# Edge messages of a graph network: summing per source node by plain scatters into ranked bins and one-hot matmuls, in place of scatter-adds into four tables

**Trace summary.** One profiled execution on the slowest core, in us unless ns is written; L12 is line 12 of the kernel. 1 busy time (PEld: TensorE's weight loads), 2 busy tenths in 40 slices (PEclk: granted clock), 3 DMA queues, 4 the chain that ended last, 5 costly groups with the idle time before them and its releaser, 6 DMA issues. The chain is left out here.

```text
span 8383.1 us, 150731 instructions
## 1 busy us (share of the span) xinstructions
PE 7102.0 (85%) x39192; PEld 5229.0 (62%) x39416; DVE 4583.8 (55%) x16340; ACT 3004.3 (36%) x6076; POOL 5821.8 (69%) x4866
## 2 busy tenths in 40 slices
PE   5888888888898899899898898968888877888883
PEld 4777777777777788788787786633333343333332
DVE  5777777767777633333333333355555546666663
ACT  2222222222222222222222222456655656666663
POOL 5788877777877788888888886245555655665653
PEclk6777777767767766676767766689999979999995
DMA  4333333323333322222222222211111111111111
GB/s 123 34 34 34 34 34 33 33 32 33 34 33 34 32 27 27 27 27 27 27 27 27 27 27 38 85 34 19 18 19 19 19 42 32 19 19 19 19 19 49
DMA packets 652815, 271.90 MB, mean 32 GB/s; under 512 B 544598, under 2 KB 600314, under 8 KB 652360
## 3 DMA queue, kind: packets, MB, share of 16 engines
q0 software_dynamic: 325280, 163.91, 18.5%
q1 hardware_dynamic: 326500, 105.06, 5.8%
q10 hardware_dynamic: 900, 1.60, 0.1%
HBM read 189.59 MB, written 80.61 MB: 32 GB/s over the span
## 5 line engine op out<-in xcount | busy, mean ns | idle before, releaser
L652 POOL DMA_INDIRECT future<-sbuf,sidx x1564 | 2525.1, 1615 | 551.2 <-issue 456.5
L1445 ACT CAST dense<-bank 128x512 bf16<-128x512 f32 x2744 | 1549.4, 587 | 981.3 <-PE bank L1456 689.3
L638 POOL DMA_INDIRECT gbuf<-in_x_dram,gidx x1564 | 1542.5, 986 | 482.1 <-issue 464.4
L1379 DVE TENSOR_SCALAR at_dst<-iota,metaf 128x512 bf16<-128x512 f16 x2758 | 912.2, 361 | 660.6 <-PE bank L1456 478.8
L1469 PE MATMUL bank<-dense,wide 128*128 128x512 bf16 x2688 | 1044.3, 388 | 251.0 <-ACT dense L1445 160.4
L1344 POOL DMA_INDIRECT gb<-x,nidx x728 | 772.8, 1061 | 584.9 <-DVE at_dst L1379 391.3
L1344 POOL DMA_INDIRECT gb<-h,nidx x728 | 757.7, 1041 | 532.5 <-DVE at_dst L1379 340.3
L1470 PE MATMUL bank<-dense,wide 128*128 128x512 bf16 x2744 | 1058.9, 386 | 14.3 <-ACT dense L1445 10.2
L1456 PE MATMUL bank<-at_dst,at_src 128*128 128x512 bf16 x2576 | 992.4, 387 | 72.7 <-DVE at_dst L1379 70.9
L964 PEld LDWEIGHTS bank<-w1pe,featT 96*128 96x128 f32 x3128 | 724.3, 270 | 306.7 <-issue 306.1
L964 PE MATMUL bank<-w1pe,featT 96*128 96x128 f32 x3128 | 818.6, 355 | 0.0
(11 more groups left out here) (255 smaller groups left out, 11566.6 us busy)
## 6 DMA issues: line engine op xcount, KB each, us to landing
gbuf<-in_x_dram,gidx POOLq DMA_INDIRECT x1564
comb<-in_edge_attr_dram SPq DMA_DIRECT2D x391, 64.0 KB
future<-sbuf,sidx POOLq DMA_INDIRECT x1564
blkb<-blkrow SPq DMA_DIRECT2D x210, 98.0 KB
future<-zero POOLq DMA_DIRECT2D x16, 800.0 KB, 17.7
fut<-future SPq DMA_DIRECT2D x100, 125.0 KB
gb<-x,nidx POOLq DMA_INDIRECT x732, 2.5
gb<-h,nidx POOLq DMA_INDIRECT x732, 2.5
```

The lines of the kernel that those rows point to most:

```text
L638: pool.indirect_dma_start(out=gbuf[:, b, q, :], out_offset=None, in_=x[:, :], in_offset=bass.IndirectOffsetOnAxis(ap=gidx[:, b, q:q + 1], ...
L652: pool.indirect_dma_start(out=future[q][:, :], out_offset=bass.IndirectOffsetOnAxis(ap=sidx[:, b, q:q + 1], axis=0), in_=sbuf[:, b, q, :], ...
L1379: dve.tensor_scalar(at_dst[:, b % RING, :], iota16[:, :], metaf[:, 1, b:b + 1], None, ALU.is_equal).then_inc(t_at, 1)
L1445: act.copy(dense[:, b % AR, :], psA[b % AR][:, :]).then_inc(t_cp, 1)
```

**Timings so far.**

| quantity | value |
|---|---|
| median of 3 runs | 8386.77 us (8382.81 to 8396.15) |
| profiled execution, its own time | 8384.91 us |
| its span in the trace | 8383.1 us |
| busy: TensorE (PE) / GpSimd (POOL) | 7102.0 us (85%) / 5821.8 us (69%) |
| busy: VectorE (DVE) / ScalarE (ACT) | 4583.8 us (55%) / 3004.3 us (36%) |
| scatter-adds (L652), gathers (L638) | 1564 each, 1615 and 986 ns each |
| DMA moved by the core | 271.90 MB, mean 32 GB/s |
| mean granted TensorE clock | 0.783 of full speed |

**Computes.**

```python
future_in = jnp.concatenate([x[n2], edge_attr], axis=1)      # n1 = src, n2 = dst (sorted)
future_out = _mlp(future_in, W1f, b1f, W2f, b2f)
future_agg = jax.ops.segment_sum(future_out, n1, num_segments=n_nodes)
past_in = jnp.concatenate([x[n1], edge_attr], axis=1)
past_out = _mlp(past_in, W1p, b1p, W2p, b2p)
past_sum = jax.ops.segment_sum(past_out, n2, num_segments=n_nodes)
past_agg = past_sum / jnp.maximum(counts, 1.0)[:, None]
out = _mlp(jnp.concatenate([past_agg, future_agg], axis=1), Wc1, bc1, Wc2, bc2)
x = _layernorm(x + out + x)
h = _sage_layer(x, src, dst, deg_inv, Wl0, bl0, Wr0)
h = _sage_layer(h, src, dst, deg_inv, Wl1, bl1, Wr1)
x = _layernorm(x + h)
```

**Modification.** The four tables and the equality sums are gone. Every message row, 64 values with a one, two codes (node within its source block, place of the destination) and a pad, 272 bytes in all, is written by a plain indirect DMA, with no addition, to a place of its own in a DRAM array `bins`: slot of its set, rank, source block. All 391 groups are ranked, not 210; the rank is turned straight into the index of the row. A set is 15 groups, and three slots are used in turn. One set later its rows are read back, 14 chunks of 7 blocks (7 x 128 rows each), one chunk beside each of 14 groups: VectorE makes 7 one-hot matrices of 128x128 from the codes, TensorE multiplies them by the rows (7 matmuls with 65 columns), and VectorE adds the result to a sum `accF` kept in SBUF. The codes read back also fill `meta`, so the twelve one-hot operations and their four matmuls are gone as well. The loop body now has 30 groups and runs 13 times; rows have three buffers. The output bias is added in the combining stage, which no longer loads tables.

```diff
+SETS = (GROUPS - 1) // SBG
+SLOTS = 3
+SPARE = 3 * GROUP
+SLOT_ROWS = SPARE + P * BLOCKS
+ROWW = D + 4
+RBN = 7
+RBC = BLOCKS // RBN
+TAG = 1024
+BINROWS = SLOTS * SLOT_ROWS
+ZREP = 51
+ZCOLS = BINROWS * ROWW // P // ZREP
+FILLED = (32, 16)
...
-    future = [nc.dram_tensor(f"future{q}", [ROWS, D], F32).ap() for q in range(TILES)]
+    bins = nc.dram_tensor("bins", [BINROWS, ROWW], F32).ap()
...
-                def clear_table(q):
-                    part = future[q].rearrange("(h p r) d -> h p (r d)", h=PARTS, p=P)
-                    for h in range(PARTS):
-                        pool.dma_start(part[h].rearrange("p (k n) -> p k n", k=ZREP),
-                                       zero[:, :].unsqueeze(1).to_broadcast([P, ZREP, ZCOLS // ZREP])).then_inc(sA_zeroed, 16)
...
+                def clear_bins(k, done):
+                    reps = ZREP // SLOTS
+                    pool.dma_start(bins.rearrange("(p r) d -> p (r d)", p=P).rearrange(
+                        "p (k n) -> p k n", k=ZREP)[:, k * reps:(k + 1) * reps, :],
+                        zero[:, :].unsqueeze(1).to_broadcast([P, reps, ZCOLS])).then_inc(done, 16)
...
+                    def load_rows(i, k, lag=0):
+                        c, cb, b0, at_set = chunk_of(i, k)
+                        at = sp.value_load(entry(slotrow_i, at_set), min_val=SPARE, max_val=SPARE + (SLOTS - 1) * SLOT_ROWS)
+                        if (k - 2) % SBG == 0:
+                            sp.wait_ge(s_scdone, passed(PERIOD * i + (k - 1 + lag)))
+                            sp.sem_inc(s_sp_open, 1)
+                        sp.wait_ge(s_prep, 7)
+                        sp.wait_ge(s_RB, read(c - 2))
+                        sp.sem_inc(s_sp_open, 1)
+                        sp.dma_start(rb[:, cb, :, :].rearrange("p j w -> p (j w)"),
+                                     bins[bass.DynSlice(at, rows_by_place), :].rearrange(
+                                         "(p k) w -> p k w", p=P)[:, b0:b0 + RBN, :].rearrange("p j w -> p (j w)")
+                                     ).then_inc(s_rbl[cb], 16)
...
-                    def scatters(g, b):
-                        if isinstance(g, int) and g == 0:
-                            pool.wait_ge(sA_zeroed, 16 * PARTS * TILES)
-                        if not (isinstance(g, int) and g == 0):
-                            for q in range(TILES):
-                                pool.wait_ge(s_sc[q], r * added + 16 * g)
-                        pool.wait_ge(s_sidx, g + 1)
-                        pool.wait_ge(s_sb, g + 1)
+                    def landed(half, b):
+                        pool.wait_ge(s_sc[b], r * added[b] + (64 * half + FILLED[b]))
                         pool.sem_inc(s_scdone, 1)
+
+                    def scatters(g, b, b3):
+                        pool.wait_ge(s_sidx, done(g))
+                        pool.wait_ge(s_row, done(g, 2))
+                        pool.sem_inc(s_open, 1)
                         for q in range(TILES):
                             pool.indirect_dma_start(
-                                out=future[q][:, :],
-                                out_offset=bass.IndirectOffsetOnAxis(ap=sidx[:, b, q:q + 1], axis=0),
-                                in_=sbuf[:, b, q, :], in_offset=None, compute_op=ALU.add).then_inc(s_sc[q], 16)
-
-                    pool.wait_ge(s_gidx, 1)
-                    gathers(0)
+                                out=bins[:, :], out_offset=bass.IndirectOffsetOnAxis(ap=sidx[:, b3, q:q + 1], axis=0),
+                                in_=rows[:, b3, q, :], in_offset=None).then_inc(s_sc[b], 16)
...
+                    with pool.Fori(0, TURNS) as i:
+                        for k in range(PERIOD):
+                            g = PERIOD * i + (k + 1)
+                            b = (k + 1) % 2
+                            pool.wait_ge(s_X, done(g - 1))
+                            gathers(g + 1, 1 - b)
+                            landed((PERIOD // 2) * i + (k + 1 - b) // 2, b)
+                            if k == 0:
+                                pool.wait_ge(s_RB, read(CHUNKS_READ * i - RBC))
+                            if k == SBG:
+                                pool.wait_ge(s_RB, read(CHUNKS_READ * i))
+                            scatters(g - 1, 1 - b, k % 3)
...
+                    def places(g, b3, at_set):
+                        dve.wait_ge(s_RK, done(g))
+                        dve.tensor_scalar(col(rank16, g), psRk, trank[:, 0:1], None, ALU.add)
+                        dve.wait_ge(s_ix, done(g - 1, 3))
+                        dve.scalar_tensor_tensor(out=idx[:, 0, :], in0=psRk, scalar=float(BLOCKS), in1=col(blkm, g),
+                                                 op0=ALU.mult, op1=ALU.add).then_inc(s_ix, 1)
+                        dve.wait_ge(s_ix, done(g - 1, 3) + 1)
+                        dve.scalar_tensor_tensor(out=idx[:, 1, :], in0=idx[:, 0, :], scalar=float(SPARE), in1=idx[:, 0, :],
+                                                 op0=ALU.is_ge, op1=ALU.mult).then_inc(s_ix, 1)
+                        dve.wait_ge(s_ix, done(g - 1, 3) + 2)
+                        dve.scalar_tensor_tensor(out=idx[:, 2, :], in0=idx[:, 1, :], scalar=float(SLOT_ROWS), in1=idx[:, 1, :],
+                                                 op0=ALU.is_lt, op1=ALU.mult).then_inc(s_ix, 1)
+                        dve.wait_ge(s_scdone, passed(g - 1))
+                        dve.wait_ge(s_ix, done(g, 3))
+                        dve.scalar_tensor_tensor(out=sidx[:, b3, :], in0=idx[:, 2, :], scalar=entry(slotcol, at_set),
+                                                 in1=col(spare_i, at_set)[:, TILES * b3:TILES * b3 + TILES],
+                                                 op0=ALU.add, op1=ALU.max).then_inc(s_sidx, 1)
+
+                    meta_v = meta[:, :, :, :].rearrange("p s c b -> p (s c b)")
+
+                    def nodes_of(i, k, to, pending=1):
+                        c, cb, b0, at_set = chunk_of(i, k)
+                        at = dve.value_load(entry(metarow_i, at_set), min_val=0, max_val=SBS * 2 * BLOCKS)
+                        dve.wait_ge(s_rbl[cb], 16 * (CHUNKS_READ // 2) * i + (16 * (READ.index(k) // 2) + 16))
+                        v = meta_v[:, bass.DynSlice(at, 2 * BLOCKS)].rearrange("p (c b) -> p c b", c=2)[:, :, b0:b0 + RBN]
+                        dve.tensor_scalar(v, rb[:, cb, :, D + 1:D + 3].rearrange("p j c -> p c j"), entry(tagcol, at_set), None,
+                                          ALU.subtract).then_inc(s_rel, 1)
+                        dve.wait_ge(s_rel, read(c))
+                        dve.wait_ge(s_RB, read(c - pending))
+                        dve.tensor_tensor(to, iota16[:, 0:P].unsqueeze(1).to_broadcast([P, RBN, P]),
+                                          v[:, 0, :].unsqueeze(2).to_broadcast([P, RBN, P]), ALU.is_equal).then_inc(s_oneR, 1)
+
+                    def add_future(i, k, ps_rb):
+                        c, cb, b0, at_set = chunk_of(i, k)
+                        dve.wait_ge(s_accF, read(c - 1))
+                        dve.wait_ge(s_RB, read(c))
+                        v = accF[:, b0:b0 + RBN, :]
+                        dve.tensor_tensor(v, v, ps_rb[:, 0:RBN * (D + 1)].rearrange("p (j d) -> p j d", j=RBN),
+                                          ALU.add).then_inc(s_accF, 1)
...
-                        for q in range(TILES):
-                            dve.tensor_scalar(place[:, q, :], iota16[:, 0:P], rk[:, q:q + 1], None,
-                                              ALU.is_equal).then_inc(s_place, 1)
-                        dve.wait_ge(s_keyf, k + 1)
-                        for q in range(TILES):
-                            for c in range(2):
-                                dve.tensor_scalar(value[:, q, c, :], iota16[:, 0:BLOCKS], keyf[:, 0, q:q + 1],
-                                                  keyf[:, c + 1, q:q + 1], ALU.is_equal, ALU.mult).then_inc(s_place, 1)
...
-                        for q in range(TILES):
-                            dve.scalar_tensor_tensor(out=equal[:, b, q, :], in0=psR[:, q * P:(q + 1) * P],
-                                                     scalar=skey[:, b, q:q + 1], in1=triu[:, :],
-                                                     op0=ALU.is_equal, op1=ALU.mult,
-                                                     accum_out=later[:, b, q:q + 1]).then_inc(s_eu, 1)
...
+                    with dve.Fori(0, TURNS) as i:
+                        for k in range(PERIOD):
+                            g = PERIOD * i + (k + 1)
+                            b = (k + 1) % 2
+                            if k in READ:
+                                nodes_of(i, k, oneR)
                             add_sums(g - 1)
...
+                            places(g, (k + 1) % 3, set_of(i, k + 1))
+                            next_indices(g, b)
                             front(g + 1, 1 - b)
...
+                    def new_rows(g, b3, at_set):
```

(192 more changed lines are left out.)

689 lines of the change are left out of this document (321 added, 368 removed).

**Estimate beforehand.** TensorE was to bound the edge stage: 11.5 us busy plus 0.6 us waits is 12.1 us a group, 391 groups 4730 us, plus 40 us last read-back, about 360 us less than before: 8040 us, between 7830 and 8320.

**Effect.** New time over old: 1.1118, so slower.

The changed kernel takes 9324.68 us (median of eight runs, 9312.1 to 9334.34) against 8384.79 us (eight runs of the kernel before): it is slower, ratio 1.1118, with a 95% interval of 1.1100 to 1.1135. The forecast was 8040 us, between 7830 and 8320.

What follows compares the result with a forecast made beforehand.

Steps and rivals of the forecast that it cites:

- The scatters: GpSimd: a plain scatter costs 0.97 instead of 1.58 us, like a gather; its group falls from 12.65 to about 10.2 us.
- TensorE becomes the limit: Edge stage: TensorE, busy about 11.5 us in every group, becomes the limit, with VectorE staying below it.
- The sum of work: TensorE per group: loses equality sums 1.58, turns 0.86, place matmuls 0.66 us; gains matmuls, 2.6 us; about 11.5 us.
- The waits: Edge stage: 0.6 us of waits a group on top of TensorE's 11.5 us, making 12.1 us a group.
- The way to a slower kernel that the forecast named: Edge stage: chain from counting to scatter keeps TensorE waiting for VectorE; 14 us a group, kernel 8730 us; any slowdown 0.11.

**Why the prediction was wrong.**

The changed kernel is slower because TensorE's granted clock stayed at its lower level, 1.2 GHz (0.50), through the whole edge stage, where it had been at 0.69 to 0.77 on average before. TensorE is then busy 995 of 1000 us, and a group of 512 edges takes 15.3 us instead of 13.5 (ranked) and 12.65 (unranked). That is what limits this kernel, but it is not the whole loss of 940 us. In a run with the clock brought back to 0.73, by padding some operands, the kernel took 8983 us, 342 us less, and waits that the slow TensorE had hidden kept it slower than before.

- **The scatters, right.** The forecast had a plain scatter cost what a gather does; it took 995 ns beside 974, where the adding one took 1580 to 1670. GpSimd fell to about half busy, and TensorE stopped waiting for gathered rows.
- **TensorE becomes the limit, right; its time, wrong.** This is the step that failed. The forecast had TensorE busy 11.5 us a group, added up from busy times and matmul rows taken at a clock of 0.69 to 0.72, as if the clock were given; at 0.50 it was busy 15.3 us. The clock depends on what TensorE runs, and the change took away four 128x128 turns (transposes by matmul) that stood right behind the hidden layers of the past message. The sum of work itself was sound: with half of those hidden-layer matmuls padded with zeros from 65 to 128 rows, which adds no matmul, the clock rose to 0.73 and TensorE was busy 11.6 us a group by the trace.
- **That what TensorE runs around the hidden layers sets the clock, shown three ways.** With the kernel before left whole and only those four turns moved behind the message matmuls, the clock fell to 0.62 and 0.55, and it took 8914 us instead of 8374; TensorE was busy about 13.8 us of a group instead of 12.0 and 11.4, and waited less. Four unused turns put back in the changed kernel raised the clock to 0.66 behind the hidden layers (9290 us) and left it at 0.50 between the ranks and the sums (9593 us). The padded rows raised it to 0.73 and took the kernel from 9325 to 8983 us. More TensorE work is not the cause: at about the same clock it was busy 11.6 us a group against 12.0 in a ranked group before, and the order of the same instructions alone cost 540 us. Nor is it that TensorE gets no rest: of the 151 rises of the clock between 300 and 4800 us of the kernel before, none came right after a gap.
- **The waits, wrong too.** The forecast put them at 0.6 us a group. In the changed kernel there are hardly any. But once the clock is up, TensorE waits 2.6 us a group ahead of the rank matmuls, for ranks that VectorE now makes in every group behind the past message's ReLU. So the forecast of 12.1 us a group would not have come at the old clock either: the padded kernel has 14.5. Letting VectorE make them ahead of that ReLU brought this to 13.7 us a group (ratio to the kernel before 1.044 instead of 1.073).
- **The way to a slower kernel that the forecast named, TensorE waiting for VectorE at 14 us a group, was not what limited this kernel, but stood right behind it.** Letting VectorE make the ranks first, without the padding, gained nothing (ratio to the kernel before 1.116 against 1.112), and VectorE is busy 460 of 1000 us. With the clock up, it is this wait that shows: 172.5 of 1000 us, in groups of 14.5 us.

The Trainium skill, in "TensorE: Matmul & The Clock Gate", section "What's actually happening", says that the throttled state is the default and that activity releases it. The trace agrees that there are two levels. It does not bear out that activity is enough to leave the lower one: TensorE was busy 995 of 1000 us, and the clock was 0.50 all the while.

What stays open: the kernel with padded rows (8983 us), and the one with padded rows and ranks first (8665 us), are still slower than the kernel before, by 7.3% and 4.4%. A part of the waits at the higher clock comes from TensorE's own signals, which come late by the trace; why was not found. Nor does any run show what about the turns, or about the rows in use, raises the clock.

**What to carry to other kernels.**

A TensorE duration read from a profile belongs to the clock of its stretch: before adding such rows up for a changed kernel, see in the trace where the clock rises, and whether the instructions that stand there are the ones that go. When the matmuls have grown and their engine has no gap left, read the granted clock first. Work taken away can cost time if it kept the clock up, and a chain that a slow engine hides comes out when the engine is made faster.

**What the runs showed of the hardware that had not been expected.**

- TensorE ran back to back at 1.2 GHz for almost 6 ms: in the changed kernel it was busy 995 of 1000 us, with 0.50 granted in every stretch of the edge stage.
- The rows in use mattered for the clock: with 63 rows of zeros more in half of the past hidden layer's matmuls, and nothing else changed in the groups, it went from 0.50 to 0.73.
- At the higher level the signals of finished matmuls lag behind the trace. In the changed kernel with four unused turns put back behind the hidden layers (9290 us), in order of time (start, duration in us, engine, line, operands, count, idle time before it and its releaser):

```profile
3016.46 0.39 PE L1047 MATMUL bank<-w1px,srcT 65*128 65x128 f32 x2
...
3017.12 0.60 PE L977 MATMUL bank<-ident,comb 128*96 128x128 f32 x4
...
3017.56 1.00 PE L984 MATMUL bank<-w2f,hid 128*128 128x64 f32 x8
...
3023.40 0.60 ACT L956 ACTIVATE hid<-bank 128x512 f32<-128x512 f32 x1 [7.71 <-remote]
```
The last matmuls of the past hidden layer end at 3016.85 us by the trace, and ScalarE, which waits for them, starts 6.5 us later, when the signals of the matmuls behind them come in as well, within 0.3 us of each other. Several of SyncE's single register instructions took about 0.7 us each in between. It is no single case: in this run the signal of the last past-hidden matmul comes a median 6.4 us behind its end where that end lies at clock 1.00 (133 groups between 300 and 5800 us), and 0.9 us where it lies at 0.50. In the kernel with padded rows it is 2.3 and 1.1 us, in the changed kernel, always at 0.50, 0.5 us. The ReLU stands behind that signal, and the ranks and the sums behind the ReLU, so by the trace this is a part of why a higher clock gave back so little. Matmul ends in the trace are modelled, so the matmuls may also have ended later than it shows; no run here separates the two, or shows the cause.
